# A macaron block on one core: group order from other durations, the causal mask in VectorE's maximum, moved value tiles and expert loads

## The diff under test

The causal mask leaves TensorE: VectorE's `tensor_reduce` becomes a `tensor_tensor_reduce` that adds a bf16 mask row and writes the masked scores back to PSUM. The scores of tile 4 (640 keys) are done as two runs of 320 columns, one on each side of a bank border, in place of 512 and 128. Value tiles 4 to 6 move from the first full group to the opening, into banks 1, 3 and 7. The five expert loads 0, 1, 5, 6 and 7 are issued inside the last attention group, 2, 3 and 4 at its last value product. The durations and priorities of `group_order` are others. The rest of the diff shifts semaphore thresholds to match.

```diff
@@ -38,6 +38,7 @@
+LARGEST = 3e38
@@ -49,6 +50,14 @@
+HOP = 0.24
...
+def scores_us(w):
...
+    return 3 * sum(max(0.111, 0.006 + 0.00044 * (hi - lo)) for lo, hi in scores_at(w // P - 1)[1])
@@ -77,10 +86,10 @@
-        add("ACT", ("attn_high", i, 0), 0.52, i + 1.2, ("values", i, i), ("attn_high", i - 1, 0), ("out", i - 2, 1))
-        add("DVE", ("attn_low", i, 0), 0.75, i + 1.2, ("attn_high", i, 0), ("attn_low", i - 1, 0))
+        add("ACT", ("attn_high", i, 0), 0.48, i + 1.2, ("values", i, i), ("attn_high", i - 1, 0), ("out", i - 2, 1))
+        add("DVE", ("attn_low", i, 0), 0.69, i + 1.2, ("attn_high", i, 0), ("attn_low", i - 1, 0))
...
-            add("PE", ("out", i, k), 0.64, i + 1.3 + 0.2 * k, ("attn_low", i, 0), ("added", i, k - 1), ("out", i - 1, 1),
+            add("PE", ("out", i, k), 0.72, i + 1.3 + 0.2 * k, ("attn_low", i, 0), ("added", i, k - 1), ("out", i - 1, 1),
@@ -92,11 +101,11 @@
-            add("PE", ("scores", i, hd), 0.06 + 3 * w / 2400, i - 0.8 + 0.2 * hd, ("scores", i, hd - 1), ("scores", i - 1, REP - 1),
+            add("PE", ("scores", i, hd), scores_us(w), i - 0.8 + 0.2 * hd, ("scores", i, hd - 1), ("scores", i - 1, REP - 1),
...
-            add("DVE", ("max", i, hd), 0.17 + w / 960, i - 0.8 + 0.2 * hd, ("scores", i, hd), ("max", i, hd - 1),
+            add("DVE", ("max", i, hd), 0.08 + w / 990, i - 0.8 + 0.2 * hd, ("scores", i, hd), ("max", i, hd - 1),
...
-            add("ACT", ("exp", i, hd), 0.38 + w / 1200, i - 0.8 + 0.2 * hd, ("max", i, hd), ("exp", i, hd - 1),
+            add("ACT", ("exp", i, hd), 0.24 + w / 1200, i - 0.8 + 0.2 * hd, ("max", i, hd), ("exp", i, hd - 1),
@@ -106,29 +115,32 @@
-            add("PE", ("turn", i, j), 0.43, at, ("exp", i, REP - 1), ("low", *bank), ("values", *ring), ("turn", *last))
-            add("ACT", ("high", i, j), 0.52, at, ("turn", i, j), ("high", *last))
-            add("DVE", ("low", i, j), 0.62, at, ("high", i, j), ("low", *last))
-            add("PE", ("values", i, j), 0.64, at + 1.0 / (i + 1), ("low", i, j), ("values", *last), ("added", i - 2, 1))
+            add("PE", ("turn", i, j), 0.44, at, ("exp", i, REP - 1), ("low", *bank), ("values", *ring), ("turn", *last))
+            add("ACT", ("high", i, j), 0.5, at, ("turn", i, j), ("high", *last))
+            add("DVE", ("low", i, j), 0.6, at, ("high", i, j), ("low", *last))
+            add("PE", ("values", i, j), 0.69, at + 1.0 / (i + 1), ("low", i, j), ("values", *last), ("added", i - 2, 1))
...
-        add("PE", ("project", w, k), 1.28, at, before[0], free, ("w_split", 0, 0) if w in ("q0", "k") else None)
-        add("ACT", ("crossed", w, k), 1.1, at, ("project", w, k), before[1], two[0])
-        add("DVE", ("straight", w, k), 0.66, at, ("crossed", w, k), before[2])
-        add("Pool", ("rotated", w, k), 4.6, at, ("crossed", w, k), ("straight", w, k), before[3])
+        add("PE", ("project", w, k), 1.39, at, before[0], free, ("w_split", 0, 0) if w in ("q0", "k") else None)
+        add("ACT", ("crossed", w, k), 1.22, at, ("project", w, k), before[1], two[0])
+        add("DVE", ("straight", w, k), 0.6, at, ("crossed", w, k), before[2])
+        add("Pool", ("rotated", w, k), 5.34, at, ("crossed", w, k), ("straight", w, k), before[3])
...
-            add("Pool", ("w_split", 0, 0), 7.0, at + 0.1, ("project", w, k), ("rotated", w, k))
+            add("Pool", ("w_split", 0, 0), 5.4, at + 0.1, ("project", w, k), ("rotated", w, k))
...
-            add("PE", ("v", t, 0), 1.39, t - 2.5, ("v", t - 1, 0))
-            add("ACT", ("v_high", t, 0), 0.6, t - 2.4, ("v", t, 0), ("v_high", t - 1, 0))
-            add("DVE", ("v_low", t, 0), 0.69, t - 2.3, ("v_high", t, 0), ("v_low", t - 1, 0))
+            place = t - 2.5 if t == NT - 1 else 0.1 + 0.25 * (t - 4)
+            if t == NT - 1:
+                add("PE", ("v", t, 0), 1.39, place)
+            add("ACT", ("v_high", t, 0), 0.6, place, ("v", t, 0), ("v_high", t - 1, 0))
+            add("DVE", ("v_low", t, 0), 0.69, place, ("v_high", t, 0), ("v_low", t - 1, 0))
...
+        later += [(("values", 1, 0), ("v_low", 6, 0)), (("scores", 4, 0), ("v_low", 5, 0))]
@@ -147,13 +159,13 @@
-            start = max([free_at[engine]] + [done[x] + (0.12 if steps[x][0] != engine else 0.07 * (engine != "PE")) for x in before])
+            start = max([free_at[engine]] + [done[x] + (HOP if steps[x][0] != engine else 0.07 * (engine != "PE")) for x in before])
...
-                start = max([start] + [done[x] + 0.12 for x in left])
+                start = max([start] + [done[x] + HOP for x in left])
@@ -169,11 +181,22 @@
-DUE = {"q1": -0.182, "q1_each": 0.383, "q0": 3.086, "q0_each": 0.322, "scores": -1.558, "max": 2.133, "exp": -0.895,
-       "turn": -0.582, "high": 0.85, "low": 0.822, "values": 1.425, "attn_high": -0.768, "attn_low": 0.788,
-       "out": -0.274, "added": 2.599, "project": -0.001, "crossed": 2.06, "straight": -2.935, "rotated": 0.513}
...
-SLACK = {"PE": 0.15, "ACT": 0.05, "DVE": 0.15, "Pool": 0}
...
+def scores_at(i):
...
+    w = (i + 1) * P
+    if w <= HALF:
+        return 0, [(0, w)]
+    if w - HALF > P:
+        return 0, [(0, HALF), (HALF, w)]
+    return HALF - w // 2, [(0, w // 2), (w // 2, w)]
...
+DUE = {"q1": 0.52, "q1_each": 0.55, "q0": 12.79, "q0_each": -0.87, "scores": -0.1, "max": 3.51, "exp": -10.28,
+       "turn": 0.18, "high": -18.47, "low": 9.71, "values": 14.03, "attn_high": 10.81, "attn_low": 8.77, "out": 2.86,
+       "added": -8.89, "project": 0.44, "crossed": 3.72, "straight": -8.98, "rotated": -8.26}
...
+SLACK = {"PE": 0.08, "ACT": 0.49, "DVE": 0, "Pool": 0.19}
@@ -181,7 +204,7 @@
-        if step[0] in ("scores", "project") or step[0] == "v" and step[1] >= 4:
+        if step[0] in ("scores", "project") or step == ("v", NT - 1, 0):
@@ -189,6 +212,9 @@
+V_BANK = [4, 5, 7, 6, 1, 3, 7]
@@ -206,8 +232,7 @@
-        if k == 0:
-            pe += [("v", 3, 0)]
+        pe += [("v", 3 + k, 0)]
@@ -302,6 +327,7 @@
+        causal = sb("causal", [P, T], BF16)
@@ -472,7 +498,7 @@
-                return 4 + t if self.first else 2 * self.slot(("v", t, 0))
+                return V_BANK[t] if t < len(V_BANK) else 2 * self.slot(("v", t, 0))
@@ -543,11 +569,13 @@
-                sp.wait_ge(S["out_ps"], 2 * NT * KVH * (f + 1))
-                sp.wait_ge(S["squared"], NT * (f + 1))
-                for e in range(E):
-                    if e == E - 2:
-                        sp.wait_ge(xs_in[0], 16 * (PAR[0] * f + 1))
+                sp.wait_ge(S["projected_qk"], 10 * KVH * (f + 1))
+                load_expert(0)
+                sp.wait_ge(S["scores_ready"], SOFT * KVH * (f + 1))
+                for e in (1, 5, 6, 7):
+                    load_expert(e)
+                sp.wait_ge(S["pv_done"], NT * KVH * (f + 1))
+                for e in (2, 3, 4):
@@ -758,10 +786,11 @@
+                        at, _ = scores_at(i % NT)
...
-                                       ps[:, 2 * slot_n:2 * slot_n + 2, :].rearrange("p b n -> p (b n)")[:, 0:w], ACT.Exp,
-                                       bias=negmax[:, m:m + 1], accum_out=rowsum[:, r:r + 1]).then_inc(S["exp_done"], 1)
+                                       ps[:, 2 * slot_n:2 * slot_n + 2, :].rearrange("p b n -> p (b n)")[:, at:at + w], ACT.Exp,
+                                       bias=negmax[:, m:m + 1], scale=-1.0, accum_out=rowsum[:, r:r + 1]).then_inc(S["exp_done"], 1)
@@ -1002,6 +1031,7 @@
+            dve.memset(causal[:, 0:T - P], 0.0)
@@ -1018,6 +1048,7 @@
+                    link(dve.tensor_copy(causal[:, T - P:T], square[:, 1, :]))
@@ -1069,8 +1100,11 @@
-                        dve.tensor_reduce(negmax[:, m:m + 1], ps[:, s:s + 2, :].rearrange("p b n -> p (b n)")[:, 0:w],
-                                          AX.X, ALU.max, negate=True).then_inc(S["max_ready"], 1)
+                        at, _ = scores_at(i % NT)
+                        row = ps[:, s:s + 2, :].rearrange("p b n -> p (b n)")[:, at:at + w]
+                        dve.tensor_tensor_reduce(out=row, in0=row, in1=causal[:, T - w:T], scale=-1.0, scalar=LARGEST,
+                                                 op0=ALU.add, op1=ALU.min, accum_out=negmax[:, m:m + 1]
+                                                 ).then_inc(S["max_ready"], 1)
@@ -1415,6 +1449,8 @@
+                        if i == 6:
+                            pe.wait_ge(S["v_low"], NT * f + 3)
@@ -1435,21 +1471,20 @@
+                            if g == 0:
+                                pe.wait_ge(S["v_low"], NT * f + 6)
...
-                        for b in range(i // 4 + 1):
-                            n1 = min(512, w - 512 * b)
-                            last = products(ps[:, 2 * s + b, 0:n1], q, parts(keysT, slice(512 * b, 512 * b + n1)),
-                                            True, b < i // 4)
...
-                        last = pe.matmul(ps[:, 2 * s + i // 4, (i % 4) * P:(i % 4 + 1) * P], square16[:, 0, :], square16[:, 1, :],
```

(13 more changed lines are left out.)

## The program it belongs to

```python
def attention(x, wq, wk, wv, wo):                 # 16 heads, 4 key heads, head size 128
    q, k, v = x @ wq, x @ wk, x @ wv              # q, k rotated (rope)
    scores = einsum('bqhd,bkhd->bhqk', q, k) / sqrt(HD)
    scores = where(causal, scores, finfo.min)
    probs = softmax(scores)
    return einsum('bhqk,bkhd->bqhd', probs, v) @ wo

def moe(x, gate_w, w1, w3, w2):                   # 8 experts, F = 512, top 2 of each token
    topv, topi = top_k(x @ gate_w, 2)
    out += w[:, e:e+1] * ((silu(x @ w1[e]) * (x @ w3[e])) @ w2[e])   # for each e

x = x + 0.5 * ffn(layernorm(x))       # ffn: h = x + attention(rmsnorm(x)); h + moe(rmsnorm(h))
x = x + rwkv(layernorm(x))
x = x + 0.5 * ffn(layernorm(x))
```

## Where the time went without the edit

| what | value |
|---|---|
| time of the profiled execution | 1353.19 us |
| its span in the trace | 1351.4 us |
| busy over the span | PE 1173.8 (87%), DVE 956.3 (71%), ACT 771.2 (57%), POOL 598.9 (44%) |
| 18 to 44 us, opening of the first attention | PE 20.22 of 26.00 busy, granted clock 0.91 |
| 44 to 75 us, start of its first full group | PE 29.40 of 31.00 busy, granted clock 0.91 |
| 435 to 485 us, router and first expert tile | PE 24.96 of 50.00 busy, granted clock 0.59, DMA share 0.84 |
| 770 to 800 us, opening of the second attention | PE 23.28 of 30.00 busy, granted clock 0.83 |

### Its profile

One profiled execution on the slowest core, in us unless ns is written; L12 is line 12 of the kernel. 1 busy time (PEld: TensorE's weight loads), 2 busy tenths in 40 slices (PEclk: granted clock), 3 DMA queues, 4 the chain that ended last, 5 costly groups with the idle time before them and its releaser, 6 DMA issues.

```text
span 1351.4 us, 18618 instructions
## 1 busy us (share of the span) xinstructions
PE 1173.8 (87%) x6576; PEld 973.6 (72%) x6576; DVE 956.3 (71%) x1799; ACT 771.2 (57%) x1510; POOL 598.9 (44%) x450
## 2 busy tenths in 40 slices
PE   5799999999999399972388689999999999849994
PEld 4688888888787378851278578878878878638883
DVE  6677777777787757648757767777777788667773
ACT  5566566666564167742453666656566665427772
POOL 4664675675610034521412376566566460014541
PEclk9899999999999589995788899999999999859997
DMA  4100100100000941124100200010010000192113
GB/s 127 36 0 2 35 1 1 35 1 1 1 1 1 319 160 51 52 71 155 51 1 1 66 1 1 1 36 1 4 33 1 1 1 1 51 349 91 53 51 116
DMA packets 48651, 66.29 MB, mean 49 GB/s; under 512 B 5808, under 2 KB 34352, under 8 KB 48432
## 3 DMA queue, kind: packets, MB, share of 16 engines
q1 hardware_dynamic: 42032, 50.94, 11.6%
q0 software_dynamic: 4416, 12.06, 2.9%
q10 hardware_dynamic: 2112, 2.10, 0.4%
HBM read 54.86 MB, written 10.22 MB: 48 GB/s over the span
## 4 chain that ended last, share of the span: by engine, by line
PE 78%; DVE 10%; ACT 4%; DMA 2%; issue 2%; POOL 2%; SPq 0%; DVEq 0%; POOLq 0%; ACTq 0%
PE ps L1389 20%; PE ps L1391 19%; PE ps L1390 19%; PE ps L1458 9%; PE ps L1518 6%; PE ps L1506 2%; PE ps L1446 1%; DVE h L1093 1%; POOL probs L695 1%; DMA xs<-rows_dram,token_of 1%; PE ps L1526 1%; PE ps L1489 1%; PE ps L1361 1%; ACT probs L762 1%; DVE negmax L1072 1%
## 5 line engine op out<-in xcount | busy, mean ns | idle before, releaser
L762 ACT ACTIVATE probs<-ps,negmax 128x128 f32<-128x128 f32 (+7 forms) x256 | 189.5, 741 | 115.6 <-DVE negmax L1072 114.0
L768 ACT ACTIVATE probsT<-ps 128x512 fp32r<-128x512 f32 x288 | 171.1, 598 | 120.7 <-PE ps L1458 118.2
L1077 DVE TENSOR_TENSOR probsT<-ps,probsT 128x512 fp32r<-128x512 f32 x288 | 196.3, 685 | 54.0 <-ACT probsT L768 52.5
L1072 DVE TENSOR_REDUCE negmax<-ps 128x1 f32<-128x128 f32 (+7 forms) x256 | 191.4, 752 | 52.4 <-PE ps L1446 50.8
L619 POOL TENSOR_TENSOR crossed<-crossed,rope 128x512 f32<-128x512 f32 x70 | 91.1, 1301 | 232.5 <-ACT crossed L749 232.5
L1458 PE MATMUL ps<-square,probs 128*128 128x128 f32 x1152 | 170.6, 274 | 5.9 <-DVE values L1067 5.9
L666 POOL DMA_INDIRECT xs<-rows_dram,token_of x46 | 68.5, 1490 | 215.3 <-DVE token_of L1168 183.7
L1458 PEld LDWEIGHTS ps<-square,probs 128*128 128x128 f32 x1152 | 135.4, 141 | 29.6 <-DVE values L1067 6.2
L1093 DVE SCALAR_TENSOR_TENSOR h<-ps,rowinv,h 128x256 f32<-128x256 f32 x256 | 122.9, 481 | 46.6 <-PE ps L1391 34.5
L1389 PE MATMUL ps<-keysT,queriesT 128*128 128x512 f32 (+3 forms) x384 | 143.3, 373 | 12.7 <-ACT probs L762 6.7
L1176 DVE TENSOR_TENSOR parts<-experts,parts 128x1024 fp32r<-128x1024 f32 x92 | 112.2, 1225 | 49.8 <-ACT parts L808 49.2
(11 more groups left out here) (237 smaller groups left out, 2891.1 us busy)
## 6 DMA issues: line engine op xcount, KB each, us to landing
experts<-in_L_ffn_w_dram SPq DMA_DIRECT2D x48, 512.0 KB, 10.2
w_in<-in_L_ffn_wq_dram SPq DMA_DIRECT2D x8, 512.0 KB, 4.0
wo_in<-in_L_ffn_wo_dram SPq DMA_DIRECT2D x8, 512.0 KB, 5.7
rows_dram<-probs ACTq DMA_DIRECT2D x4, 512.0 KB, 10.1
probs<-y_dram SPq DMA_DIRECT2D x8, 256.0 KB, 4.5
mixT<-y_dram SPq DMA_DIRECT2D x8, 256.0 KB, 5.6
probs<-in_L_attn_x_dram SPq DMA_DIRECT2D x2, 512.0 KB, 4.7
w_in<-in_L_ffn_wk_dram SPq DMA_DIRECT2D x8, 128.0 KB, 4.8
```

The lines of the kernel that those rows point to most:

```text
L762: act.activation(probs[:, i % 2, k, 0:w], ps[:, 2 * slot_n:2 * slot_n + 2, :].rearrange("p b n -> p (b n)")[:, 0:w], ACT.Exp, bias=negmax[ ...
L768: act.activation(probsT[:, m % 3, 0, :], ps[:, 4 + m % 2, :], ACT.Copy).then_inc(S["probsT_high"], 1)
L1072: dve.tensor_reduce(negmax[:, m:m + 1], ps[:, s:s + 2, :].rearrange("p b n -> p (b n)")[:, 0:w], AX.X, ALU.max, negate=True).then_inc(S["m ...
L1077: dve.tensor_tensor(probsT[:, m % 3, 1, :], ps[:, 4 + m % 2, :], probsT[:, m % 3, 0, :].bitcast(F32), ALU.subtract).then_inc(S["probsT_low ...
```

## On the chip

Faster: a run takes 3.6% less time than it did.

The changed kernel takes 1302.5 us (1302.08 to 1303.33, 4 runs), against 1351.62 us before in the same session: a ratio of 0.9638, with a 95% interval of 0.9622 to 0.9655. That is 49 us less; 43 were forecast.

The account below looks back on a forecast made before the run. TensorE was taken to bound the kernel where most of the change acts. Mask 23, tile 4 5, openings 7, gather 6 and order 2 us sum to 43 us, so 1308 us, between 1293 and 1326.

Parts of the forecast that it names:

- What bounds the kernel: Attention groups: TensorE bounds them, busy 97.11 of 98.00 us in a full group; VectorE at 72.70 leaves 25 us of room.
- The way to a slower time: Attention groups: masked maximum 0.9 us slower on each of 256 makes VectorE the limit, about 1365 us; chance of slower 0.04.
- The mask: Attention groups on TensorE: each mask put at 0.09 us, 32 in a group and eight groups, 23 us saved.
- The order: Attention groups: longer hops between engines may take back some of each group's 0.9 us idle and hidden stalls, 2 us.
- The value tiles: Two openings: three value tiles of about 1.4 us move into TensorE's idle time; 3 to 4 us per attention, 7 in all.
- the larger half: Openings: three value tiles of about 1.4 us each lie in TensorE's 6 and 7 us idle, not in the full group.
- The other half of that step: Openings: the first transposes stop waiting for the fourth value tile; counted within the 7 us, no size of its own.
- The expert loads: Behind the router: with most experts loaded earlier the token gather is about 3 us quicker, twice, 6 us in all.
- Tile 4: Tile 4's scores: six passes of 320 columns take 0.86 us against 1.02; 0.16 us saved 32 times, 5 us.

## Looking back

### Why the prediction was right, and where a step of it was wrong

The main cause of the 49 us is that TensorE, which bounds the eight attention groups, got less to do and waits less; the eight groups hold 48.4 of the 50.9 us between the profiled executions. The two large parts are the mask's move and the new order. With only the mask matmuls moved into VectorE's maximum the kernel before went from 1351.4 to 1332.9 us; with them put back, the changed kernel went from 1302.5 to 1323.8 us. With only the scheduler's numbers changed, the kernel before went to 1341.3 us; with them put back, the changed kernel went to 1323.7 us. Moving the value tiles gives 6.6 us more and the earlier expert loads 3.9.

**What bounds the kernel: right.** TensorE is busy for 92.77 of the 92.98 us of a full group, at a granted clock of 1.00, and VectorE for 73.74. The way to a slower time, a masked maximum so slow that VectorE becomes the limit, did not come: the maximum takes 761 ns in the mean against 752, and 142 ns to read the accumulator, and VectorE's busy time in a group rose by 1.0 us.

**The mask, forecast at 23 us: right in kind, a little too high.** It gave 18.5 us alone and 21.3 us inside the finished change, 0.072 and 0.083 us for each of 256 masks, where 0.09 was assumed; in the traces the eight groups differ by 19.1 and 20.8 us. In the old order some of the place it left was filled by waits: TensorE's idle time in a full group rose from 0.9 to 1.5 us. In the new order a full group with masks has none at all, and each mask is worth 0.087 us there. The assumed size was reached by a wrong step: part of the slow first pass behind a mask was put down to any change of operands. From score passes to value passes the first one takes 0.24 us, as inside a run of passes; behind a mask and behind transposes it is 0.32. By the Trainium skill, "TensorE: Matmul & The Clock Gate", section "Back-to-back issue gap", a sustained stream of matmuls of 128 columns has about 81 ns from one to the next; the mask has that size, but it stands alone between larger matmuls, and the 72 to 87 ns measured for it are near that figure. The same section has about 131 ns for 512 columns; the passes of split float32 here take 230 ns at a granted clock of 1.00, and the measurement decides.

**The order, forecast at 2 us: wrong, and the step that failed.** The prediction took the 0.9 us in which TensorE was not busy in a full group as nearly all that an order could win. But the busy times of matmuls overlap, and their sum covers short waits: with the new order alone a full group got 1.9 us shorter, of which only 0.9 us were idle time, and the busy time of the same matmuls fell from 97.16 to 96.18 us. In the changed kernel the new order is worth 2.4 to 2.9 us in each of the three later groups. In a full group of the changed kernel with the old order, TensorE's weight loads waited 2.5 us in five places for an exponential to free a score slot, one of the two places in PSUM that take scores and projections; with the new order 0.3 us. In all, the order gives 10.1 us alone and 21.2 us in the finished change.

**The value tiles, forecast at 7 us with the opening: right in size and in the larger half.** With them back in the first full group the changed kernel takes 1309.1 us, 6.6 more. As forecast, they went into idle time: some 4.1 us of matmuls left the first full group, which takes 102.89 us with them and 97.21 without, and the openings, 26.3 and 25.0 us with them back in the group, are 27.2 and 26.1 in the changed kernel. Part of that is a granted clock of 1.00 in its second opening: with the old expert loads the same instructions ran at 0.86 there and took 28.4 us. The other half of that step failed: the first transposes do stop waiting for the fourth value tile, 3.11 us, but the last moved value tile now waits 3.05 us, for an earlier one to leave its bank, so nothing is won there.

What the prediction did not have is that this move and the new order need each other. With the old order, the mask's move, tile 4, the value tiles and the loads together leave opening and first group at 127.2 us; with the mask's move alone they take 127.7. So there the value tiles and tile 4 gain 0.4 us together, in the first module. With the value tiles in the first group, the new order brings nothing in it: 105.45 us before and 106.27 with the order alone, and without masks 102.63 in the old order and 102.89 in the new. With the value tiles gone from it, the new order takes it from 100.05 to 97.21 us. The difference between costing about 1 us and saving 2 to 3, once in each module, is some 7 us, the larger part of why the order is worth 11 us more inside the change than alone.

**The expert loads, forecast at 6 us: right in kind, too high.** They are worth 3.9 us: with the old loads the changed kernel takes 1306.4 us. The wait for the first gathered tokens fell by 2.7 us in the first module and 2.3 in the second, near the 3 assumed. But then a new wait ends last: VectorE is in the middle of 4.63 us of splitting expert weights when the tokens have come, and 0.7 us are lost again in each module.

**Tile 4, forecast at 5 us: not tried alone.** Groups that differ by it and little else are 0.4 us apart (95.77 and 96.18 us), so some 3 us for eight, an estimate.

The total came within 6 us of the forecast partly by luck, as the errors went both ways: the mask and the loads together were put 4 to 7 us too high, and the order 8 to 19 us too low. The parts are not additive: what comes back when each of mask, order, value tiles and loads is undone in the changed kernel adds up to 53 us, without tile 4, where the whole change gives 49. Why the order gives more in the later groups too, 2.4 to 2.9 us in place of 1.9 to 2.4, no run separates; the missing masks and tile 4 are both possible.

### What to carry to other kernels

Where one engine bounds a stage, take work off it and re-make the order in the same step: the order was worth 10.1 us alone and 21.2 us with the rest of the change. What a list order can still win is not the idle time of a matmul row; look at the waits of the weight loads too. A transfer moved off a path pays until the next thing on it ends last: look at what the other engines are doing at the time to which the data moves forward. And where the granted clock moves, compare the stretches at 1.00 and not the totals alone.

### What the runs showed of the hardware that was not expected

The maximum that also adds a mask and writes the whole row back to PSUM takes VectorE almost as long as the plain reduction of the same row, with a short second instruction behind it. This is the changed kernel's maximum, by instruction (ns min/median/max):

```profile
L1105 DVE CUSTOM_DVE_ANT_0 ps<-ps,causal x256: 283/768/1266, 32.5 to 1100.0; 128x128 f32<-128x128 f32 x20, 128x384 f32<-128x384 f32 x16, 128x512 f32<-128x512 f32 x16, 128x640 f32<-128x640 f32 x16
L1105 DVE DVE_READ_ACCUMULATOR2_ANT negmax<- x256: 131/142/145, 32.7 to 1101.2; 128x1 f32 x128
```

The plain one, in the changed kernel with the mask back on TensorE, needs no second instruction:

```profile
L1105 DVE TENSOR_REDUCE negmax<-ps x256: 278/742/1226, 32.6 to 1120.6; 128x1 f32<-128x128 f32 x20, 128x1 f32<-128x384 f32 x16, 128x1 f32<-128x512 f32 x16, 128x1 f32<-128x640 f32 x16
```

The Trainium skill has, in "VectorE: DVE Perf Modes", section "Two Vector instructions with no wait between them", that an operation which writes out its accumulator is two instructions; the trace agrees, with 142 ns for the second. It starts before the first one's record ends (one maximum runs from 240.48 us for 0.56 us, and its read starts at 240.95), and a group of 32 maxima grew by 1.0 us of VectorE's busy time in all, less than the 4.5 us of 32 times 142 ns.

A switch between transposes and split products shows no cost of its own on TensorE in these traces: the first pass behind four transposes seems 0.09 us slower (0.32 against 0.23 us), but the four transposes take 0.35 us to its start, where four times the usual distance of 0.109 us would be 0.44, so the sum is unchanged.
